# Key/value projection of a decoder layer: plain float32 matmuls in place of three split ones

## The chip, the cores and the metric

The kernel runs on one NeuronCore of one Trainium2 chip. The metric is the time of one execution on the device in microseconds (us), as the median of several runs. Engines are named PE (TensorE; PEld is its weight load), DVE (VectorE), ACT (ScalarE), POOL (GpSimd) and SP (SyncE, which issues the DMAs here).

## The reference

One decoder layer in float32 on x of 32 x 64 tokens (2,048 tokens) of 512 features: a small-headed causal self-attention, a cross-attention against a context of the same size, and a gated feed-forward part with dequantised weights, each behind a layer norm and added to x. The part that matters here is the key and value side of the cross-attention:

```python
k = (key @ Wk).reshape(nb, q_len, KVH, D).transpose(0, 2, 1, 3)     # KVH = 8, D = 128, key = value = ctx
v = (value @ Wv).reshape(nb, q_len, KVH, D).transpose(0, 2, 1, 3)   # Wk, Wv: 512 x 1024 float32
k = k * cos + _rotate_half(k) * sin
```

## The kernel before, in words

The kernel has five stages, each a block that all engines finish before the next: setup, `self_attention`, `cross_keys_values`, `cross_attention`, `feed_forward`. The change touches `cross_keys_values` and one unused semaphore of the setup.

`cross_keys_values` (L758) computes all keys and values of the cross-attention and stores them in DRAM (`k_scratch`, `v_scratch`). It runs over four groups (turns) of 512 tokens. In each turn there are eight "k" steps (one key head each, transposed: 128 features x 512 tokens, over four slices of the 512 inputs), eight "v" steps (128 tokens x 512 value columns, four slices) and four "ct" steps, in which PE transposes the next turn's context tiles (L970) into PSUM. So each turn multiplies 16 x 4 = 64 products of a 128x128 stationary and a 128x512 moving operand, 256 in all. The order is written out by hand in `steps` (L794): v0, k0, k1, k2, v1, k3, v2, ..., k7, v6, v7, and then ct0 to ct3. "rope" steps lie one k step behind.

Operands are float32, but the matmuls read the type F32R. Each operand is therefore held as two F32R tiles: the high half, a copy written as F32R by ACT, and the low half, which DVE computes as the float32 value minus the high half. A product is then three matmuls:

```python
def split3(nc, out, wh, wl, xh, xl, first, last):
    nc.tensor.matmul(out, wh, xh, start=first, stop=False)          # L114
    nc.tensor.matmul(out, wh, xl, start=False, stop=False)          # L115
    return nc.tensor.matmul(out, wl, xh, start=False, stop=last)    # L116
```

The page's lines L114 to L116 are these, for all stages; the stage is told by its tiles (`psK`, `wkx_`, `wvx_`, `ctx_`). The profile writes the stationary operand's name and the moving one's after the arrow in no fixed order.

Weights: SP loads the 4 MB of Wk and Wv in 16 chunks of 256 KB (L843) into a ring of four float32 buffers `stage_kv`. `weights()` on ACT writes the high half of each chunk (L890) and on DVE the low half (L928); chunk c may be loaded when chunk c-4 is split. Both `weights()` loops stand ahead of the loop over turns on their engines. PE waits for `w_lo` (L974, L984).

Context: the four transposed tiles of a turn are written to `ctx_h` by ACT (L898), then to `ctx_l` by DVE (L940). The first v step of a turn waits until all four banks of the ct steps have been read, which is the reading by DVE for `ctx_l`. There are four PSUM banks, used in rotation by `Banks` (L78).

After a k step, ACT swaps the halves of the heads (L904, L905), DVE multiplies by the cosine (L946), POOL the swapped half by the sine (L878), DVE adds (L952), ACT and DVE write the result as two float16 halves (L916, L955), SP stores it (L853). After a v step ACT copies it out (L910), SP stores it (L859).

Of the kernel before, what the change touches and what calls it, by code (L numbers as in the profile page):

```python
# [16 lines left out]
F32 = mybir.dt.float32  # L17
# [8 lines left out]
P = 128  # L26
# [92 lines left out]
def build(nc, io, out):  # L119
# [3 lines left out]
    with outer:  # L123
# [54 lines left out]
        with ExitStack() as ctx:  # L178
# [9 lines left out]
            tab_l = at("tab_l", XT + 28, [1024], F32R)  # L188
            mask_i = at("mask_i", ER + 24, [T], I32)
            psT = [ctx.enter_context(nc.psum_tensor(f"psT{n}", [P, 512], F32)) for n in range(4)]  # L190
            loaded = Signal(nc, ctx, "setup_loaded", step=16)
            pos_in = Signal(nc, ctx, "pos_in", step=16)
            mask_in = Signal(nc, ctx, "mask_in", step=16)
            x_in = [Signal(nc, ctx, f"x_in{q}", step=16) for q in range(GROUPS)]
# [563 lines left out]
def cross_keys_values(nc, at, io, m):  # L758

    WR, XT, ER, F0 = m["WR"], m["XT"], m["ER"], m["F0"]  # L760
    cosx, sinx, ident, kscr, vscr = m["cosx"], m["sinx"], m["ident"], m["kscr"], m["vscr"]
    wk_h = at("wkx_h", WR, [G * KT * P], F32R)
    wk_l = at("wkx_l", WR + 16, [G * KT * P], F32R)
    wv_h = at("wvx_h", ER, [KT * 1024], F32R)
    wv_l = at("wvx_l", ER + 16, [KT * 1024], F32R)
    ct_h = at("ctx_h", XT, [KT * GT], F32R)
    ct_l = at("ctx_l", XT + 8, [KT * GT], F32R)
    cin = at("ctx_in", F0, [4 * D], F32)
    RING = 4
    stage = at("stage_kv", F0 + 8, [RING * 512], F32)  # L770
    t1 = at("t1k", F0 + 16, [2 * GT], F32)
    sw = at("swk", F0 + 20, [2 * GT], F32)
    ks = at("k_out", F0 + 24, [2 * 2 * GT], F16)
# [1 line left out]
    with ExitStack() as ctx:  # L775
# [2 lines left out]
        def sig(name, per, step=1):  # L778
            return Signal(nc, ctx, name, per, step, base=1)

        w_in = [sig(f"k_w_in{r}", 0, 16) for r in range(RING)]
        w_hi, w_lo = sig("k_w_hi", 0), sig("k_w_lo", 0)
        c_in = [sig(f"ctx_in{t}", 1, 16) for t in range(4)]
        s_cp, s_ch, s_cl = sig("k_ctxT_psum", 4), sig("k_ctxT_hi", 4), sig("k_ctxT_lo", 4)
        s_kp, s_sw, s_t1, s_t2, s_r = sig("k_psum", 8), sig("k_swapped", 8), sig("k_cos_term", 8), sig("k_sin_term", 8), sig("k_roped", 8)
        s_rh, s_rl = sig("k_hi", 8), sig("k_lo", 8)
        s_ko = [sig(f"k_stored{r}", 4, 16) for r in range(2)]
# [11 lines left out]

        def readers(use):  # L800
            kind, n, ahead = use
            return {"ct": (s_cl, n), "k": (s_t1, n), "v": (s_v, n)}[kind] + (ahead,)

        bank = Banks(ps, [use for use in steps if use[0] != "rope"], readers)

        def program(eng, step, weights=lambda: None, rstd=lambda: None):

            for use in steps[-4:]:
                step(0, use[0], use[1], use)
            weights()  # L810
            with eng.Fori(0, GROUPS - 1) as i:
                for use in steps:
                    step(i + use[2], use[0], use[1], use)
            rstd()
            for use in steps[:-4]:
                step(GROUPS - 1, use[0], use[1], use)
# [1 line left out]

        chunk_order = [("v", 2 * k) for k in range(KT)] + [("k", g) for g in range(3)]
        chunk_order += [("v", 2 * k + 1) for k in range(KT)] + [("k", g) for g in range(3, G)]  # L820
        chunks = []
        for kind, c in chunk_order:
            cols = slice(c * 512, (c + 1) * 512)
            if kind == "k":
                src = io["wk"].rearrange("(k p) n -> p k n", p=P)[:, :, c * P:(c + 1) * P]
                chunks.append((src, KT, wk_h[:, cols], wk_l[:, cols]))
            else:
                src = io["wv"][(c // 2) * P:(c // 2 + 1) * P, (c % 2) * 512:(c % 2 + 1) * 512]
                chunks.append((src, 1, wv_h[:, cols], wv_l[:, cols]))
        st = lambda c: stage[:, (c % RING) * 512:(c % RING + 1) * 512]  # L830

        @block.sync
        def _(sp):
            start(sp, *c_in, *w_in, *s_ko, *s_vo)
            def load_ctx(tile, t):
                sp.dma_start(cin[:, t * D:(t + 1) * D], io["ctx"][bass.ds(tile * P, P), :]).then_inc(c_in[t].sem, 16)

            for t in range(4):
                load_ctx(t, t)
            for c, (src, a, hi, lo) in enumerate(chunks):  # L840
                sp.wait_ge(w_lo.sem, w_lo.at(0, c - RING))
                dst = st(c) if a == 1 else st(c).rearrange("p (a b) -> p a b", a=a)
                sp.dma_start(dst, src).then_inc(w_in[c % RING].sem, 16)  # L843

            def turn(i, more):
                for n in range(4 if more else 0):
                    sp.wait_ge(s_cp.sem, s_cp.at(i, n))
                    load_ctx((i + 1) * 4 + n, n)
                for kind, n, _ in steps[:-4]:
                    if kind == "rope":  # L850
                        sp.wait_ge(s_rl.sem, s_rl.at(i, n))
                        settle(sp, m)
                        sp.dma_start(kscr[n][:, :, bass.ds(i * GT, GT)],  # L853
                                     ks[:, (n % 2) * 2 * GT:(n % 2 + 1) * 2 * GT].rearrange("p (a t) -> p a t", a=2)
                                     ).then_inc(s_ko[n % 2].sem, 16)
                    if kind == "v":
                        sp.wait_ge(s_v.sem, s_v.at(i, n))
                        settle(sp, m)
                        sp.dma_start(vscr[bass.ds(i * GT + (n // 2) * P, P), (n % 2) * 512:(n % 2 + 1) * 512],  # L859
                                     vs[:, (n % 2) * 512:(n % 2 + 1) * 512]).then_inc(s_vo[n % 2].sem, 16)  # L860

            with sp.Fori(0, GROUPS - 1) as i:
                turn(i, True)
            turn(GROUPS - 1, False)
            for r in range(2):
                sp.wait_ge(s_ko[r].sem, s_ko[r].at(GROUPS, -1))
                sp.wait_ge(s_vo[r].sem, s_vo[r].at(GROUPS, -1))
# [14 lines left out]

        @block.scalar
        def _(act):
            start(act, w_hi, s_ch, s_sw, s_rh, s_v)

            def weights():
                for c, (src, a, hi, lo) in enumerate(chunks):
                    act.wait_ge(w_in[c % RING].sem, w_in[c % RING].at(0, c // RING))
                    nc.scalar.activation(hi, st(c), ACT.Copy).then_inc(w_hi.sem, 1)  # L890

            def step(i, kind, n, use):
                if kind == "ct":
                    act.wait_ge(s_cp.sem, s_cp.at(i, n))

                    act.wait_ge(s_vp.sem, s_vp.at(i, -1))
                    dst = ct_h[:, :].rearrange("p (k t) -> p k t", k=KT)[:, :, n * P:(n + 1) * P]
                    nc.scalar.activation(dst, bank[use][:, :].rearrange("p (k t) -> p k t", k=KT),  # L898
                                         ACT.Copy).then_inc(s_ch.sem, 1)
                if kind == "k":  # L900
                    o = (n % 2) * GT
                    act.wait_ge(s_kp.sem, s_kp.at(i, n))
# [13 lines left out]
                    nc.scalar.activation(ks[:, (n % 2) * 2 * GT:(n % 2) * 2 * GT + GT], t1[:, (n % 2) * GT:(n % 2 + 1) * GT],  # L916
                                         ACT.Copy).then_inc(s_rh.sem, 1)

            program(act, step, weights, lambda: norm.scalar(act))

        @block.vector
        def _(v):
            start(v, w_lo, s_cl, s_t1, s_r, s_rl)

            def weights():
                for c, (src, a, hi, lo) in enumerate(chunks):
                    v.wait_ge(w_hi.sem, w_hi.at(0, c))
                    nc.vector.tensor_tensor(lo, st(c), hi.bitcast(F32), ALU.subtract).then_inc(w_lo.sem, 1)  # L928

            def rstd():  # L930
                for t in range(TILES):
# [1 line left out]
                norm.vector(v)  # L933

            def step(i, kind, n, use):
                if kind == "ct":
                    v.wait_ge(s_ch.sem, s_ch.at(i, n))
                    hi = ct_h[:, :].rearrange("p (k t) -> p k t", k=KT)[:, :, n * P:(n + 1) * P]
                    lo = ct_l[:, :].rearrange("p (k t) -> p k t", k=KT)[:, :, n * P:(n + 1) * P]
                    nc.vector.tensor_tensor(lo, bank[use][:, :].rearrange("p (k t) -> p k t", k=KT), hi.bitcast(F32),  # L940
                                            ALU.subtract).then_inc(s_cl.sem, 1)
                if kind == "k":
                    o = (n % 2) * GT
                    v.wait_ge(s_sw.sem, s_sw.at(i, n))
# [10 lines left out]
                    nc.vector.tensor_tensor(ks[:, 2 * o + GT:2 * o + 2 * GT], t1[:, o:o + GT], ks[:, 2 * o:2 * o + GT],  # L955
                                            ALU.subtract).then_inc(s_rl.sem, 1)

            program(v, step, weights, rstd)

        @block.tensor  # L960
        def _(pe):
            start(pe, s_cp, s_kp, s_vp)

            def step(i, kind, n, use):
# [6 lines left out]
                                                   cin[:, n * D + k * P:n * D + (k + 1) * P], ident[:, :])  # L971
                    last.then_inc(s_cp.sem, 1)
                if kind == "k":
                    pe.wait_ge(w_lo.sem, w_lo.at(0, chunk_order.index(("k", n))))  # L974
                    pe.wait_ge(s_cl.sem, s_cl.at(i, 3))
                    for k in range(KT):
                        c = (n * KT + k) * P
                        last = split3(nc, bank[use][:, :], wk_h[:, c:c + P], wk_l[:, c:c + P],
                                      ct_h[:, k * GT:(k + 1) * GT], ct_l[:, k * GT:(k + 1) * GT], k == 0, k == KT - 1)
                    last.then_inc(s_kp.sem, 1)  # L980
                if kind == "v":
                    t, h = n // 2, n % 2
                    pe.wait_ge(s_cl.sem, s_cl.at(i, t))
                    pe.wait_ge(w_lo.sem, w_lo.at(0, chunk_order.index(("v", 2 * (KT - 1) + h))))  # L984
                    for k in range(KT):
                        c, w = k * GT + t * P, k * 1024 + h * 512
                        last = split3(nc, bank[use][:, :], ct_h[:, c:c + P], ct_l[:, c:c + P],
                                      wv_h[:, w:w + 512], wv_l[:, w:w + 512], k == 0, k == KT - 1)
                    last.then_inc(s_vp.sem, 1)

            program(pe, step)
# [717 lines left out]
```

## Time and profile before

| what | value |
|---|---|
| time, median of 3 runs | 2253.02 us (2252.68 to 2256.31) |
| the profiled execution, its span from first to last instruction | 2252.9 us |
| mean granted TensorE clock | 0.924 of full speed |
| PE busy | 1936.9 us (86%) in 12,512 matmuls |
| DVE, ACT, POOL busy | 1485.5, 885.9, 503.4 us |
| stage `cross_keys_values` | about 545 to 756 us of the span |
| its first and its last product | start at 557.21, end at 750.87 us |

The page divides the span among engines and cuts it into slices; a table of windows gives the busy time of each engine inside a stretch; a timeline lists instructions in order of time with their start and duration. Matmuls are pipelined: the duration of one (0.39 us here) is longer than the distance from one start to the next, and the distance is what a stream of them costs.

### The profile page before, as it was taken

How to read it: one execution, taken by the hardware profiler on the slowest of the kernel's cores; microseconds unless marked ns; L12 is line 12 of the kernel's file. 1: busy time of each engine (PE TensorE's matmuls, PEld its weight loads, DVE VectorE, ACT ScalarE, POOL GpSimd, SP SyncE). 2: the span in 40 equal slices, each digit the busy share in tenths (PEclk: the TensorE clock that was granted, in tenths of full speed). 3: DMA queues.
4: the chain of work that ended last, by engine and by line, in shares of the span. 5: the costliest groups of instructions: out<-in, count | busy, mean ns of one | idle time of the engine just before them, and what ended most of it. 6: DMA issues, size and time to landing. Idle time of an engine off the chain costs nothing. (4 is left out here: it accounts for less than half of the span.)

```text
span 2252.9 us, 35606 instructions
## 1 busy us (share of the span) xinstructions
PE 1936.9 (86%) x12512; PEld 1538.4 (68%) x12512; DVE 1485.5 (66%) x2378; ACT 885.9 (39%) x1595; POOL 503.4 (22%) x502
## 2 busy tenths in 40 slices
PE   4777776766999789999999999999998699999999
PEld 3555555655777567776777777777776488888887
DVE  6697888784555577777777777777777644444443
ACT  2555454653444344444444434444442322222121
POOL 0544343430222122222222222222221000000000
PEclk8868686866999899999999999999999799999999
DMA  5000000002422301101020101111100311111101
GB/s 190 1 2 1 2 1 2 1 2 68 143 98 94 103 29 38 38 27 47 9 65 9 51 23 42 33 37 37 37 19 1 112 57 47 47 47 45 38 0 75
DMA packets 87513, 96.85 MB, mean 43 GB/s; under 512 B 10240, under 2 KB 62592, under 8 KB 87296
## 3 DMA queue, kind: packets, MB, share of 16 engines
q1 hardware_dynamic: 82432, 94.13, 13.0%
q10 hardware_dynamic: 4992, 1.49, 0.3%
q8 instruction: 61, 1.00, 0.2%
q14 instruction: 28, 0.23, 0.0%
HBM read 74.63 MB, written 20.97 MB: 42 GB/s over the span
## 5 line engine op out<-in xcount | busy, mean ns | idle before, releaser
L1343 POOL TENSOR_TENSOR swx<-swx,sinx 128x512 f32<-128x512 f32 x128 | 170.9, 1336 | 361.0 <-ACT swx L1299 361.0
L114 PE MATMUL psX<-wo_h,ot_h 128*128 128x512 f32 x512 | 209.6, 409 | 37.6 <-DVE x_res L1419 37.6
L114 PE MATMUL psX<-xtx_h,wq_h 128*128 128x512 f32 x512 | 215.3, 421 | 3.9 <-issue 3.9
L116 PE MATMUL psX<-xtx_h,wq_l 128*128 128x512 f32 x512 | 202.5, 396 | 0.0
L115 PE MATMUL psX<-xtx_l,wq_h 128*128 128x512 f32 x512 | 201.9, 394 | 0.0
L116 PE MATMUL psX<-wo_h,ot_l 128*128 128x512 f32 x512 | 200.3, 391 | 0.0
L115 PE MATMUL psX<-wo_l,ot_h 128*128 128x512 f32 x512 | 200.1, 391 | 0.0
L114 PE MATMUL psF<-xtf_h,wgu_h 128*128 128x512 f32 x448 | 177.2, 395 | 9.3 <-issue 7.6
L1638 DVE TENSOR_TENSOR hf<-psF,silu 128x512 f32<-128x512 f32 x56 | 38.7, 691 | 213.6 <-PE psF L116 212.3
L115 PE MATMUL psF<-xtf_l,wgu_h 128*128 128x512 f32 x448 | 176.3, 394 | 0.0
L116 PE MATMUL psF<-xtf_h,wgu_l 128*128 128x512 f32 x448 | 176.0, 393 | 0.0
L1307 ACT ACTIVATE q_h<-t1x 128x512 f16<-128x512 f32 x128 | 80.8, 631 | 238.5 <-DVE t1x L1375 238.5
L706 DVE TENSOR_SCALAR qm_h<-qa_h,small 128x256 f16<-128x256 f16 x256 | 152.6, 710 | 0.0
L114 PEld LDWEIGHTS psX<-wo_h,ot_h 128*128 128x128 f32 x512 | 96.3, 188 | 78.0 <-DVE ot_l L1413 36.9
L1381 DVE TENSOR_TENSOR q_l<-t1x,q_h 128x512 f16<-128x512 f32 x128 | 88.6, 692 | 89.2 <-ACT q_h L1307 89.2
L1352 POOL TENSOR_TENSOR pr_x<-pr_x,mx_x 128x512 f32<-128x512 f32 x64 | 66.8, 1043 | 356.7 <-DVE mx_x L1394 356.7
L1369 DVE TENSOR_TENSOR t1x<-psX,cosx 128x512 f32<-128x512 f32 x128 | 88.1, 689 | 82.6 <-ACT swx L1299 82.6
L1312 ACT ACTIVATE pr_x<-pr_x 128x512 f32<-128x512 f32 x64 | 40.4, 631 | 258.7 <-POOL pr_x L1352 258.7
L1375 DVE TENSOR_TENSOR t1x<-t1x,swx 128x512 f32<-128x512 f32 x128 | 136.9, 1070 | 0.0
L114 PEld LDWEIGHTS psX<-xtx_h,wq_h 128*128 128x128 f32 x512 | 97.8, 191 | 30.9 <-issue 11.9
L1419 DVE TENSOR_TENSOR x_res<-psX,x_res 128x512 f32<-128x512 f32 x128 | 87.6, 684 | 41.8 <-PE psX L116 41.8
L116 PEld LDWEIGHTS psX<-xtx_h,wq_l 128*128 128x128 f32 x512 | 97.4, 190 | 22.8
(194 smaller groups left out, 5104.2 us busy)
## 6 DMA issues: line engine op xcount, KB each, us to landing
v_scratch<-v_out SPq DMA_DIRECT2D x32, 256.0 KB, 2.2
k_scratch<-k_out SPq DMA_DIRECT2D x32, 256.0 KB, 2.4
stage_x<-in_wq SPq DMA_DIRECT2D x32, 256.0 KB, 2.7
k_x<-k_scratch SPq DMA_DIRECT2D x32, 256.0 KB, 3.3
v_x<-v_scratch SPq DMA_DIRECT2D x32, 256.0 KB, 3.4
stage_x<-in_wo SPq DMA_DIRECT2D x32, 256.0 KB, 2.9
x_res<-in_x SPq DMA_DIRECT2D x4, 1024.0 KB, 13.6
ctx_in<-in_ctx SPq DMA_DIRECT2D x16, 256.0 KB, 3.5
```

What stands on the lines that cost most here:

```text
L114: nc.tensor.matmul(out, wh, xh, start=first, stop=False)
L115: nc.tensor.matmul(out, wh, xl, start=False, stop=False)
L116: return nc.tensor.matmul(out, wl, xh, start=False, stop=last)
L706: mask_heads(lambda dst, src, h: nc.vector.tensor_scalar(dst, src, h, None, ALU.mult), "qa_h", qm_h, n).then_inc(s_qmh.sem, 1)
L1307: nc.scalar.activation(dst[:, :, n, :], t1[:, (n % 2) * GT:(n % 2 + 1) * GT].rearrange("p (c q) -> p c q", q=S), ACT.Copy).then_inc(s_rh.s ...
L1312: nc.scalar.activation(pr[:, n * 512:(n + 1) * 512], pr[:, n * 512:(n + 1) * 512], ACT.Exp, scale=SCALE_X).then_inc(s_exp.sem, 1)
L1343: nc.gpsimd.tensor_tensor(sw[:, o:o + GT], sw[:, o:o + GT], sinx[:, c:c + GT], ALU.mult).then_inc(s_t2.sem, 1)
L1352: nc.gpsimd.tensor_tensor(v3, v3, mb, ALU.subtract).then_inc(s_sub.sem, 1)
L1369: nc.vector.tensor_tensor(t1[:, o:o + GT], psQ[n % 2][:, :], cosx[:, c:c + GT], ALU.mult).then_inc(s_t1.sem, 1)
L1375: nc.vector.tensor_tensor(t1[:, o:o + GT], t1[:, o:o + GT], sw[:, o:o + GT], ALU.add).then_inc(s_r.sem, 1)
L1381: nc.vector.tensor_tensor(lo, t1[:, o:o + GT].rearrange("p (c q) -> p c q", q=S), hi, ALU.subtract).then_inc(s_rl.sem, 1)
L1419: nc.vector.tensor_tensor(xr(y), psY[n % 2][:, :], xr(y), ALU.add).then_inc(s_xr.sem, 1)
```

## The change

The two-tile forms of the weights and of the transposed context go; each is one plain float32 tile. SP loads the weights right into these tiles, with no ring and no waits. `weights()` on ACT and on DVE is gone, as is DVE's part of the ct step; ACT's copy of the transposed context is kept and writes float32. A product is one `matmul` on plain float32 operands instead of three on F32R halves. The order of steps, the banks and all that follows a product stay.

```diff
-    wk_h = at("wkx_h", WR, [G * KT * P], F32R)
-    wk_l = at("wkx_l", WR + 16, [G * KT * P], F32R)
-    wv_h = at("wvx_h", ER, [KT * 1024], F32R)
-    wv_l = at("wvx_l", ER + 16, [KT * 1024], F32R)
-    ct_h = at("ctx_h", XT, [KT * GT], F32R)
-    ct_l = at("ctx_l", XT + 8, [KT * GT], F32R)
+    wk = at("wkx", WR, [G * KT * P], F32)
+    wv = at("wvx", ER, [KT * 1024], F32)
+    ct = at("ctx_t", XT, [KT * GT], F32)
...
+        wk_in = [sig(f"k_wk_in{r}", 0, 16) for r in range(3)]
+        wv_in = [sig(f"k_wv_in{h}", 0, 16) for h in range(2)]
+        KPART = (0, 0, 0, 1, 1, 2, 2, 2)
...
-            return {"ct": (s_cl, n), "k": (s_t1, n), "v": (s_v, n)}[kind] + (ahead,)
+            return {"ct": (s_ct, n), "k": (s_t1, n), "v": (s_v, n)}[kind] + (ahead,)
...
-            for c, (src, a, hi, lo) in enumerate(chunks):
-                sp.wait_ge(w_lo.sem, w_lo.at(0, c - RING))
-                dst = st(c) if a == 1 else st(c).rearrange("p (a b) -> p a b", a=a)
-                sp.dma_start(dst, src).then_inc(w_in[c % RING].sem, 16)
+            for kind, c in chunk_order:
+                if kind == "k":
+                    sp.dma_start(wk[:, c * 512:(c + 1) * 512].rearrange("p (k n) -> p k n", k=KT),
+                                 io["wk"].rearrange("(k p) n -> p k n", p=P)[:, :, c * P:(c + 1) * P]).then_inc(wk_in[KPART[c]].sem, 16)
+                else:
+                    sp.dma_start(wv[:, c * 512:(c + 1) * 512],
+                                 io["wv"][(c // 2) * P:(c // 2 + 1) * P, (c % 2) * 512:(c % 2 + 1) * 512]).then_inc(wv_in[c % 2].sem, 16)
...
-            def weights():
-                for c, (src, a, hi, lo) in enumerate(chunks):
-                    act.wait_ge(w_in[c % RING].sem, w_in[c % RING].at(0, c // RING))
-                    nc.scalar.activation(hi, st(c), ACT.Copy).then_inc(w_hi.sem, 1)
...
-            def weights():
-                for c, (src, a, hi, lo) in enumerate(chunks):
-                    v.wait_ge(w_hi.sem, w_hi.at(0, c))
-                    nc.vector.tensor_tensor(lo, st(c), hi.bitcast(F32), ALU.subtract).then_inc(w_lo.sem, 1)
...
-                if kind == "ct":
-                    v.wait_ge(s_ch.sem, s_ch.at(i, n))
...
-                    nc.vector.tensor_tensor(lo, bank[use][:, :].rearrange("p (k t) -> p k t", k=KT), hi.bitcast(F32),
-                                            ALU.subtract).then_inc(s_cl.sem, 1)
...
-                        last = split3(nc, bank[use][:, :], wk_h[:, c:c + P], wk_l[:, c:c + P],
-                                      ct_h[:, k * GT:(k + 1) * GT], ct_l[:, k * GT:(k + 1) * GT], k == 0, k == KT - 1)
+                        last = nc.tensor.matmul(bank[use][:, :], wk[:, c:c + P], ct[:, k * GT:(k + 1) * GT],
+                                                start=(k == 0), stop=(k == KT - 1))
...
-                        last = split3(nc, bank[use][:, :], ct_h[:, c:c + P], ct_l[:, c:c + P],
-                                      wv_h[:, w:w + 512], wv_l[:, w:w + 512], k == 0, k == KT - 1)
+                        last = nc.tensor.matmul(bank[use][:, :], ct[:, c:c + P], wv[:, w:w + 512],
+                                                start=(k == 0), stop=(k == KT - 1))
```

PE's waits for `w_lo` become waits for `wk_in` and `wv_in`, those for `s_cl` waits for `s_ct`.

## Rows read from the trace of the kernel before

**Rows 1.** The page, parts 1 and 4: busy time by engine; the chain that ended last.

```profile
PE 1936.9 (86%) x12512; PEld 1538.4 (68%) x12512; DVE 1485.5 (66%) x2378; ACT 885.9 (39%) x1595; POOL 503.4 (22%) x502
...
PE 21%; DVE 1%; issue 0%; ACT 0%; ACTq 0%; DVEq 0%
```

**Rows 2.** Windows of the stage: length, then busy us of PE, PEld, DVE, ACT, POOL.

```profile
572.20:605.00 32.80, 32.77 (x144) 27.10 (x145) 20.34 (x24) 16.82 (x29) 10.31 (x8) 1.00 0.29 106
...
662.00:704.00 42.00, 42.00 (x193) 34.95 (x191) 20.51 (x24) 18.57 (x33) 10.34 (x8) 1.00 0.23 85
```

**Rows 3.** Timeline, PE, turn 1: start, duration; 66 starts apart.

```profile
589.83 0.39 PE L116 MATMUL psK<-wvx_h,ctx_l 128*128 128x512 f32 x1
...
604.79 0.39 PE L116 MATMUL psK<-wvx_h,ctx_l 128*128 128x512 f32 x1
```

**Rows 4.** Timeline of the stage's beginning, all engines.

```profile
553.83 2.51 ACT L890 ACTIVATE wvx_h<-stage_kv 128x512 fp32r<-128x512 f32 x4 [0.70 <-DMA stage_kv<-in_wv]
554.49 2.57 DVE L928 TENSOR_TENSOR wvx_l<-stage_kv,wvx_h 128x512 fp32r<-128x512 f32 x4 [0.63 <-ACT wvx_h L890]
...
557.21 0.76 PE L114 MATMUL psK<-wvx_h,ctx_h 128*128 128x512 f32 x1 [4.71 <-DVE wvx_l L928]
...
562.89 0.43 PE L115 MATMUL psK<-ctx_l,wkx_h 128*128 128x512 f32 x1
...
570.68 0.39 PE L116 MATMUL psK<-ctx_h,wkx_l 128*128 128x512 f32 x1
...
572.23 0.50 PE L114 MATMUL psK<-wvx_h,ctx_h 128*128 128x512 f32 x1 [1.16 <-ACT v_out L910]
```

**Rows 5.** Timeline around the end of turn 1.

```profile
605.02 1.91 PE L970 MATMUL psK<-ident,ctx_in 128*128 128x128 f32 x16
605.10 0.63 ACT L916 ACTIVATE k_out<-t1k 128x512 f16<-128x512 f32 x1 [0.87 <-DVE t1k L952]
...
605.63 0.58 ACT L910 ACTIVATE v_out<-psK 128x512 f32<-128x512 f32 x1
...
606.11 2.05 ACT L898 ACTIVATE ctx_h<-psK 128x512 fp32r<-128x512 f32 x4
...
606.73 2.48 DVE L940 TENSOR_TENSOR ctx_l<-psK,ctx_h 128x512 fp32r<-128x512 f32 x4 [0.28 <-ACT ctx_h L898]
```

**Rows 6.** Timeline, PE, beginning of turn 2; seven starts between the last two.

```profile
609.46 0.47 PE L114 MATMUL psK<-wvx_h,ctx_h 128*128 128x512 f32 x1 [2.53 <-DVE ctx_l L940]
...
611.05 0.63 PE L114 MATMUL psK<-wvx_h,ctx_h 128*128 128x512 f32 x1
...
614.04 0.45 PE L115 MATMUL psK<-ctx_l,wkx_h 128*128 128x512 f32 x1
```

**Rows 7.** Groups by line, PEld and PE, stage's stretch.

```profile
L114 PEld LDWEIGHTS psK<-ctx_h,wkx_h 128*128 128x128 f32 x128 | 24.3, 190 | 5.1
...
L970 PE MATMUL psK<-ident,ctx_in 128*128 128x128 f32 x48 | 5.7, 272 | 0.0
```

**Rows 8.** Groups by line, the engines behind the products, same stretch.

```profile
L952 DVE TENSOR_TENSOR t1k<-t1k,swk 128x512 f32<-128x512 f32 x32 | 41.4, 1295 | 0.0
...
L955 DVE TENSOR_TENSOR k_out<-t1k,k_out 128x512 f16<-128x512 f32 x32 | 22.2, 692 | 23.0 <-ACT k_out L916 23.0
L946 DVE TENSOR_TENSOR t1k<-psK,cosx 128x512 f32<-128x512 f32 x32 | 22.1, 692 | 63.4 <-ACT swk L905 63.4
```

**Rows 9.** Timeline of the stage's end.

```profile
750.48 0.39 PE L116 MATMUL psK<-wvx_h,ctx_l 128*128 128x512 f32 x1
...
751.24 0.58 ACT L910 ACTIVATE v_out<-psK 128x512 f32<-128x512 f32 x1
...
752.15 0.53 SPq L853 DMA_DIRECT2D k_scratch<-k_out  x1
752.79 0.54 SPq L859 DMA_DIRECT2D v_scratch<-v_out  x1
...
756.02 1.78 SPq L1168 DMA_DIRECT2D stage_x<-in_wq  x4
```

More of the change, by code:

```diff
@@ L190, in build @@
             psT = [ctx.enter_context(nc.psum_tensor(f"psT{n}", [P, 512], F32)) for n in range(4)]
-            loaded = Signal(nc, ctx, "setup_loaded", step=16)
             pos_in = Signal(nc, ctx, "pos_in", step=16)
@@ L761, in cross_keys_values @@
     cosx, sinx, ident, kscr, vscr = m["cosx"], m["sinx"], m["ident"], m["kscr"], m["vscr"]
-    wk_h = at("wkx_h", WR, [G * KT * P], F32R)
-    wk_l = at("wkx_l", WR + 16, [G * KT * P], F32R)
-    wv_h = at("wvx_h", ER, [KT * 1024], F32R)
-    wv_l = at("wvx_l", ER + 16, [KT * 1024], F32R)
-    ct_h = at("ctx_h", XT, [KT * GT], F32R)
-    ct_l = at("ctx_l", XT + 8, [KT * GT], F32R)
+    wk = at("wkx", WR, [G * KT * P], F32)
+    wv = at("wvx", ER, [KT * 1024], F32)
+    ct = at("ctx_t", XT, [KT * GT], F32)
     cin = at("ctx_in", F0, [4 * D], F32)
-    RING = 4
-    stage = at("stage_kv", F0 + 8, [RING * 512], F32)
     t1 = at("t1k", F0 + 16, [2 * GT], F32)
@@ L779, in sig @@
             return Signal(nc, ctx, name, per, step, base=1)
-        w_in = [sig(f"k_w_in{r}", 0, 16) for r in range(RING)]
-        w_hi, w_lo = sig("k_w_hi", 0), sig("k_w_lo", 0)
+        wk_in = [sig(f"k_wk_in{r}", 0, 16) for r in range(3)]
+        wv_in = [sig(f"k_wv_in{h}", 0, 16) for h in range(2)]
         c_in = [sig(f"ctx_in{t}", 1, 16) for t in range(4)]
-        s_cp, s_ch, s_cl = sig("k_ctxT_psum", 4), sig("k_ctxT_hi", 4), sig("k_ctxT_lo", 4)
+        KPART = (0, 0, 0, 1, 1, 2, 2, 2)
+        s_cp, s_ct = sig("k_ctxT_psum", 4), sig("k_ctxT", 4)
         s_kp, s_sw, s_t1, s_t2, s_r = sig("k_psum", 8), sig("k_swapped", 8), sig("k_cos_term", 8), sig("k_sin_term", 8), sig("k_roped", 8)
@@ L801, in readers, with program @@
             kind, n, ahead = use
-            return {"ct": (s_cl, n), "k": (s_t1, n), "v": (s_v, n)}[kind] + (ahead,)
+            return {"ct": (s_ct, n), "k": (s_t1, n), "v": (s_v, n)}[kind] + (ahead,)
         bank = Banks(ps, [use for use in steps if use[0] != "rope"], readers)
-        def program(eng, step, weights=lambda: None, rstd=lambda: None):
+        def program(eng, step, rstd=lambda: None):
             for use in steps[-4:]:
                 step(0, use[0], use[1], use)
-            weights()
             with eng.Fori(0, GROUPS - 1) as i:
@@ L820, in cross_keys_values @@
         chunk_order += [("v", 2 * k + 1) for k in range(KT)] + [("k", g) for g in range(3, G)]
[L821 to L830, printed above, removed]
         @block.sync
         def _(sp):
-            start(sp, *c_in, *w_in, *s_ko, *s_vo)
+            start(sp, *c_in, *wk_in, *wv_in, *s_ko, *s_vo)
             def load_ctx(tile, t):
@@ L884, in _ @@
         def _(act):
-            start(act, w_hi, s_ch, s_sw, s_rh, s_v)
-            def weights():
-                for c, (src, a, hi, lo) in enumerate(chunks):
-                    act.wait_ge(w_in[c % RING].sem, w_in[c % RING].at(0, c // RING))
-                    nc.scalar.activation(hi, st(c), ACT.Copy).then_inc(w_hi.sem, 1)
+            start(act, s_ct, s_sw, s_rh, s_v)
             def step(i, kind, n, use):
@@ L896, in step @@
                     act.wait_ge(s_vp.sem, s_vp.at(i, -1))
-                    dst = ct_h[:, :].rearrange("p (k t) -> p k t", k=KT)[:, :, n * P:(n + 1) * P]
+                    dst = ct[:, :].rearrange("p (k t) -> p k t", k=KT)[:, :, n * P:(n + 1) * P]
                     nc.scalar.activation(dst, bank[use][:, :].rearrange("p (k t) -> p k t", k=KT),
-                                         ACT.Copy).then_inc(s_ch.sem, 1)
+                                         ACT.Copy).then_inc(s_ct.sem, 1)
                 if kind == "k":
@@ L917, in step @@
                                          ACT.Copy).then_inc(s_rh.sem, 1)
-            program(act, step, weights, lambda: norm.scalar(act))
+            program(act, step, lambda: norm.scalar(act))
         @block.vector
         def _(v):
-            start(v, w_lo, s_cl, s_t1, s_r, s_rl)
-            def weights():
-                for c, (src, a, hi, lo) in enumerate(chunks):
-                    v.wait_ge(w_hi.sem, w_hi.at(0, c))
-                    nc.vector.tensor_tensor(lo, st(c), hi.bitcast(F32), ALU.subtract).then_inc(w_lo.sem, 1)
+            start(v, s_t1, s_r, s_rl)
             def rstd():
@@ L935, in step @@
             def step(i, kind, n, use):
-                if kind == "ct":
-                    v.wait_ge(s_ch.sem, s_ch.at(i, n))
-                    hi = ct_h[:, :].rearrange("p (k t) -> p k t", k=KT)[:, :, n * P:(n + 1) * P]
-                    lo = ct_l[:, :].rearrange("p (k t) -> p k t", k=KT)[:, :, n * P:(n + 1) * P]
-                    nc.vector.tensor_tensor(lo, bank[use][:, :].rearrange("p (k t) -> p k t", k=KT), hi.bitcast(F32),
-                                            ALU.subtract).then_inc(s_cl.sem, 1)
                 if kind == "k":
@@ L956, in step @@
                                             ALU.subtract).then_inc(s_rl.sem, 1)
-            program(v, step, weights, rstd)
+            program(v, step, rstd)
         @block.tensor
@@ L973, in step @@
                 if kind == "k":
-                    pe.wait_ge(w_lo.sem, w_lo.at(0, chunk_order.index(("k", n))))
-                    pe.wait_ge(s_cl.sem, s_cl.at(i, 3))
+                    pe.wait_ge(wk_in[KPART[n]].sem, wk_in[KPART[n]].at(0, KPART.count(KPART[n]) - 1))
+                    pe.wait_ge(s_ct.sem, s_ct.at(i, 3))
                     for k in range(KT):
                         c = (n * KT + k) * P
-                        last = split3(nc, bank[use][:, :], wk_h[:, c:c + P], wk_l[:, c:c + P],
-                                      ct_h[:, k * GT:(k + 1) * GT], ct_l[:, k * GT:(k + 1) * GT], k == 0, k == KT - 1)
+                        last = nc.tensor.matmul(bank[use][:, :], wk[:, c:c + P], ct[:, k * GT:(k + 1) * GT],
+                                                start=(k == 0), stop=(k == KT - 1))
                     last.then_inc(s_kp.sem, 1)
@@ L982, in step @@
                     t, h = n // 2, n % 2
-                    pe.wait_ge(s_cl.sem, s_cl.at(i, t))
-                    pe.wait_ge(w_lo.sem, w_lo.at(0, chunk_order.index(("v", 2 * (KT - 1) + h))))
+                    pe.wait_ge(s_ct.sem, s_ct.at(i, t))
+                    pe.wait_ge(wv_in[h].sem, wv_in[h].at(0, KT - 1))
                     for k in range(KT):
                         c, w = k * GT + t * P, k * 1024 + h * 512
-                        last = split3(nc, bank[use][:, :], ct_h[:, c:c + P], ct_l[:, c:c + P],
-                                      wv_h[:, w:w + 512], wv_l[:, w:w + 512], k == 0, k == KT - 1)
+                        last = nc.tensor.matmul(bank[use][:, :], ct[:, c:c + P], wv[:, w:w + 512],
+                                                start=(k == 0), stop=(k == KT - 1))
                     last.then_inc(s_vp.sem, 1)
```

## The prediction

> **What bounds the kernel now.** I read the page's busy times first, then a table of windows over the changed stage, then the timeline inside it. The busy times say that PE is the fullest engine [rows 1], but that is an average over five stages; the chain that ended last reaches back over only a fifth of the span and so never comes to this stage [rows 1]. The question has to be put to the stage. There the windows answer: in the middle of a turn PE is busy for 32.77 of 32.80 us and 42.00 of 42.00 us, at clock 1.00, while DVE is at about half and ACT at 0.45 to 0.5 [rows 2]. So inside a turn nothing but PE sets the pace. The work before and behind this stage is untouched and each stage is a block of its own, so what the stage gains or loses the kernel gains or loses.
>
> The timeline gives the price of a product. Between the two rows of [rows 3] lie 66 starts in 14.96 us, 0.2267 us each (the 0.39 us printed is one matmul's own length, and they overlap). A product of three is 0.680 us. The stage from its first product (557.21) to the end of its last (750.48 + 0.39 = 750.87) takes 193.7 us [rows 4, 9], made of:
>
> - 768 matmuls x 0.2267 = 174.1 us;
> - three turn ends at 4.4 us from the first transpose to the next product (605.02 to 609.46 [rows 5, 6]; the other two look the same within 0.2), 13.1 us;
> - the cold start: 13 matmuls between 557.21 and 562.89, 5.7 us for 2.9 us of work at full clock, 2.7 us lost [rows 4];
> - one more such stretch after the first turn end, 7 matmuls in 2.99 us, 1.4 us lost [rows 6]: 0.427 us each, which is 512 columns at 1.2 GHz, the lower level;
> - 1.3 us between 570.68 and 572.23, beyond one start's 0.23, in which PE waits for ACT's copy of v0, late because ACT still stands in `weights()` [rows 4];
> - a rest of 1.1 us.
>
> **The change, part by part.**
>
> *The products, which decide.* 768 F32R matmuls go, 256 plain float32 ones come. Their price stands nowhere in the trace: the only plain float32 operands that PE reads there are those of the transposes. So bounds. One F32R matmul is one pass of 512 columns through the array, 0.2267 us, and a plain one could be no cheaper: 0.227 us. The transposes come next: 16 in 1.91 us, 0.119 us for 128 columns [rows 5]; four times that for 512 columns is 0.478 us. The upper side comes from what the split itself tells. The kernel keeps low halves because an F32R operand doesn't hold all bits of a float32, so the array takes a part of the bits in one pass. If the engine does inside one instruction what `split3` does by hand, it splits each operand in two and has high x high, high x low, low x high, and low x low: the kernel leaves the fourth out, an instruction that promises float32 has no reason to. That is four passes. Priced at 4 x 0.2267 a product costs 0.907 us. Priced at 4 x 512 columns at the full clock (half of the 0.427 us of the lower level, 0.2133) plus the 0.0133 us that the F32R matmul takes beyond it, once instead of four times, 0.867 us; with no such addition, 0.853 us. I take the middle of 0.907 and 0.867, 0.887 us, because the trace can't say whether the addition belongs to a pass or to an instruction. I choose four passes over the transposes' rate because a transpose only moves numbers through the array and needs no partial products of halves.
>
> The Trainium skill, page "FP8 and Floating Point Precision", section "TensorE Precision Notes", says that true FP32 takes four passes through the array, for the four products of high and low halves. By that rule the stage's products are 4/3 of what they were; by the transposes' rate they would be 0.70 of it. The transposes are no witness against it either, if one goes by the page "TensorE: Matmul & The Clock Gate", section "Terms", where the transpose mode is called four times faster for FP32. No row here shows a plain float32 product.
>
> So products: 256 x 0.887 = 227.1 us (from 218.4 to 232.2), where 174.1 stood: **+53.0 us** (+44.3 to +58.1). This needs the weight loads hidden. Now a load takes 0.19 us beside a matmul every 0.227 us and costs nothing [rows 7]. With 0.887 us of passes there is room for two loads of that length.
>
> *Turn ends.* DVE's low half of the context goes (0.69 us each, 2.48 us in the row of four [rows 5]). What is late next is ACT: the copy of v7, then four context copies, 2.05 us. Before, ACT's v7 copy was also held up by the k_out copy at 605.10; with products of 3.5 us a step the rope of k7 is done before v7 ends, so it starts about 0.3 us sooner. Chain: v7 copy from 605.3, context copies 605.8 to 607.9, PE at 608.1 (0.25 us behind, as it now stands behind DVE's end at 609.21). The turn end costs 3.1 us instead of 4.4: **-3.8 us** for three. Zero if something else holds PE, so 0 to -4.5.
>
> *Weights.* 16 ACT copies and 16 DVE subtractions go. Beside running PE they cost nothing; they cost ahead of the first product and in the one stall. The first product waits for DVE's fourth subtraction (to 557.06), while ACT began each copy 0.63 us behind the last from 553.83, so the fourth chunk had landed by 555.72 [rows 4]. PE may start at about 555.7: **-1.5 us**. At most -3.2 (if all landed by 553.8), at least 0: SP now issues 12 further chunks at once, and should those share the transfer engines with the first four, these land later. The first k step needs three more chunks; it comes 3.5 us or, at the lower clock, 6.8 us later, which I take to be time enough. The stall of **-1.3 us** goes, as ACT is free for v0's copy.
>
> *The clock.* PE idles from the block's start as before, so the first 5.7 us again run at 1.2 GHz. What is lost is half of that time, whatever a product consists of: 0 difference. The second dip (1.4 us) may stay or go, and may come at another turn end, which is shorter now: 0, within 1.4 both ways.
>
> *Stage end.* SP's last k store is issued at 752.15 and the v store behind it at 752.79, 1.9 us after PE's end [rows 9]. The k7 rope will be done early, the v copy starts 0.1 us behind PE and its store is issued about 0.8 us behind: **-1.1 us** (0 to -1.2).
>
> *Nothing:* the setup's unused semaphore; POOL's and DVE's rope work, which stays and has more time per turn.
>
> Sum: 53.0 - 3.8 - 1.5 - 1.3 - 1.1 = **+45.3 us**. On the profiled execution's span of 2252.9 us that is 2298.2; the median of the runs is 2253.0, so the same number serves. I predict **2298 us**, 2.0% slower.
>
> **Rivals.**
>
> *A plain product runs at the transposes' rate* (0.478 us). For it: the only plain float32 rows. Against: no partial products in them. 256 x 0.478 = 122.4, -51.7, and with the small terms (-7.7) 2193.5 us. This is the rival on the other side; it turns the sign where a product costs less than 0.71 us (174.1 + 7.7 over 256).
>
> *One pass*, 0.227 us: 58 us of PE. Then PE no longer sets the pace. DVE needs 8 x (1.30 + 0.69 + 0.69) = 21.4 us a turn [rows 8], ACT about as much. A turn of some 25 us, 100 in all for 193.7: about 2157 us. Against it: the low halves would never have been worth anything.
>
> *Three passes inside the instruction*: the products cost what they do now, only the small terms count, -7.7: 2245 us.
>
> *The weight loads show.* If the array has to take the high and the low weights between passes with nothing under way, each product gets 0.19 or 0.38 us on top: +49 or +97, 2347 to 2395 us. Against: every load in this stage lies beside a matmul now [rows 7].
>
> *The clock stays at its lower level in the float32 products*: 4 x 0.427 = 1.71 us each, 437 us, some 2508 us. Against: PE stays as full as before, and before it held 1.00.
>
> **How the numbers follow.** Four passes with hidden loads 0.82; the transposes' rate 0.04; one pass 0.03; three passes 0.03; loads that show 0.06; the low clock 0.02. The first has its bounds in the terms: below, 0.853 us a product (-8.7) and the start at its best and the dip gone (-3), 2286; above, 0.907 (+5.1) and the turn ends, start and stage end giving nothing (+6.4), 2310. I take the range a little further up, to 2318, to hold a load that shows in a small part (0.03 us a product is 8 us), and down to 2285. A difference under 0.2% (4.5 us) can't be told from none. Slower by more: 0.82 + 0.06 + 0.02 = 0.90, of which I give 0.01 to "within"; faster: 0.04 + 0.03 + 0.03 = 0.10.
>
> **What would show it.** In the new profile: plain matmuls of the stage about 0.89 us apart, or groups of passes that add up to it; PE busy throughout a turn at clock 1.00; turns of 64 x 0.887 + 3.1 = 59.9 us where 49 stood; the first product before 556; nothing of DVE between ACT's context copies and the first v product; the stage some 45 us longer and all other stages as long as now. The prediction is wrong if the distance between products is anything else than 0.85 to 0.93 us: 0.01 us there is 2.6 us of the time.

## The result, and the profile after

The changed kernel takes 2287.06 us (median of 4 runs, 2285.27 to 2290.07) against 2253.35 us of the kernel before on the same chip (median of 4, 2252.68 to 2256.31): ratio 1.015, 95% interval 1.0136 to 1.0164. It is slower by 34 us. The forecast was 2298 us in a range of 2285 to 2318, so the result lies 2 us inside the lower edge. Its profiled execution spans 2286.4 us, 33.5 more than that of before.

Where the time lies, by windows of the kernel after (length, then busy us and instructions of PE, PEld, DVE, ACT, POOL, then clock, DMA share, GB/s): the stages around `cross_keys_values`, and one stretch within a turn.

```profile
0.00:545.00 545.00, 369.16 (x4160) 298.91 (x4160) 430.23 (x802) 266.38 (x539) 194.64 (x214) 0.77 0.07 21
545.00:790.00 245.00, 232.33 (x576) 106.37 (x576) 83.77 (x114) 84.22 (x146) 40.60 (x32) 0.97 0.29 103
790.00:2286.00 1496.00, 1376.90 (x7520) 1082.98 (x7520) 949.82 (x1430) 525.55 (x894) 268.09 (x256) 0.98 0.13 40
...
577.09:604.56 27.47, 27.47 (x66) 12.16 (x64) 10.62 (x12) 9.18 (x16) 5.07 (x4) 1.00 0.23 83
```

Within the turn PE is again busy all the time at clock 1.00, as in [rows 2], and DVE is busy for 0.39 of the window, where the two windows of [rows 2] have 0.62 and 0.49. PEld is at 0.44, where it was at 0.83: the loads became fewer. From SP's first context load to its first load of the next stage the stage takes 244.2 us (545.04 to 789.22) where it took 210.5 (545.56 to 756.02): +33.7 us. The rest of the kernel moved by 0.2 us.

The groups of the products from 560 to 780 us, which answer to [rows 7] and show what a plain matmul is made of (the window cuts off the first and last v records):

```profile
L948 PE MATMUL psK<-ctx_t,wkx 128*128 128x512 f32 x256 | 113.8, 592 | 0.0
L957 PE MATMUL psK<-wvx,ctx_t 128*128 128x512 f32 x237 | 106.5, 593 | 3.2 <-ACT ctx_t L879 3.2
L948 PEld LDWEIGHTS psK<-ctx_t,wkx 128*128 128x128 f32 x255 | 48.5, 190 | 61.0 <-issue 61.0
```

The k steps issue 128 products, and the profile has 256 matmul records and as many loads for them. A plain float32 matmul is two records, each with a load of its own of 0.19 us. The timeline gives their distance (start, duration):

```profile
573.66 3.60 PE L948 MATMUL psK<-ctx_t,wkx 128*128 128x512 f32 x8
...
601.12 3.60 PE L948 MATMUL psK<-ctx_t,wkx 128*128 128x512 f32 x8
```

From 573.66 to 601.12 lie 64 records: 0.4291 us each, 0.858 us a product, against 0.680 for the three F32R matmuls of [rows 3]. At 2.4 GHz 0.4267 us is 1,024 cycles, twice 512 columns, and 0.0025 us are left over. Two records take the time of 4 x 512 columns: the cost of four passes. The rows don't tell whether a record is two passes of 512 columns or one at half the speed.

The stage's beginning, first turn end and stage end, which answer to [rows 4, 5, 9]:

```profile
546.83 1.85 SPq L828 DMA_DIRECT2D wvx<-in_wv  x4
...
553.93 6.16 PE L957 MATMUL psK<-wvx,ctx_t 128*128 128x512 f32 x8 [2.21 <-DMA wvx<-in_wv]
...
559.92 10.46 PE L948 MATMUL psK<-ctx_t,wkx 128*128 128x512 f32 x24
...
570.23 3.60 PE L957 MATMUL psK<-wvx,ctx_t 128*128 128x512 f32 x8
...
611.42 1.91 PE L940 MATMUL psK<-ident,ctx_in 128*128 128x128 f32 x16
611.62 0.60 ACT L891 ACTIVATE v_out<-psK 128x512 f32<-128x512 f32 x1 [0.94 <-PE psK L957]
...
612.14 2.07 ACT L879 ACTIVATE ctx_t<-psK 128x512 f32<-128x512 f32 x4
...
614.45 3.67 PE L957 MATMUL psK<-wvx,ctx_t 128*128 128x512 f32 x8 [1.11 <-ACT ctx_t L879]
617.96 10.46 PE L948 MATMUL psK<-ctx_t,wkx 128*128 128x512 f32 x24
```

The timeline of the stage's end:

```profile
778.50 7.03 PE L957 MATMUL psK<-wvx,ctx_t 128*128 128x512 f32 x16
...
785.56 0.60 ACT L891 ACTIVATE v_out<-psK 128x512 f32<-128x512 f32 x1 [1.02 <-PE psK L957]
786.25 0.34 SPq L845 DMA_DIRECT2D v_scratch<-v_out  x1
789.22 1.79 SPq L1138 DMA_DIRECT2D stage_x<-in_wq  x4
```

Nothing stands between the first products any more (no stall after k2, at 570.23), the turn end takes 3.0 us (611.42 to 614.45), and behind it the records come at full clock (3.51 us for eight, where [rows 6] had a stretch at half of it).

### The profile page after: what moved, and what is told of

It is laid out like the page before. It is cut to its first block and busy times, and to the rows that moved or that the text cites. A ratio compares the mean times of both kernels' runs of the same rounds, so it can differ in the third digit from the quotient of the medians.

```text
span 2286.4 us, 35032 instructions
## 1 busy us (share of the span) xinstructions
PE 1978.4 (87%) x12256; PEld 1488.3 (65%) x12256; DVE 1463.8 (64%) x2346; ACT 876.2 (38%) x1579; POOL 503.3 (22%) x502
## 5 line engine op out<-in xcount | busy, mean ns | idle before, releaser
L957 PE MATMUL psK<-wvx,ctx_t 128*128 128x512 f32 x256 | 117.3, 604 | 5.4 <-ACT ctx_t L879 3.2
```

Of the source, the lines that this page charges most:

```text
L957: last = nc.tensor.matmul(bank[use][:, :], ct[:, c:c + P], wv[:, w:w + 512], start=(k == 0), stop=(k == KT - 1))
```

## The experiments

All kernels are edits of one of the two in `cross_keys_values` alone. A stage's length below is that from SP's first context load to its first load of the next stage, in the profiled execution; before it is 210.5, in the changed kernel 244.2 us.

### e1: the plain product alone

```diff
-    wk_h = at("wkx_h", WR, [G * KT * P], F32R)        # likewise wv_h and ct_h
+    wk_h = at("wkx_h", WR, [G * KT * P], F32)
...
-                        last = split3(nc, bank[use][:, :], wk_h[:, c:c + P], wk_l[:, c:c + P],
-                                      ct_h[:, k * GT:(k + 1) * GT], ct_l[:, k * GT:(k + 1) * GT], k == 0, k == KT - 1)
+                        last = nc.tensor.matmul(bank[use][:, :], wk_h[:, c:c + P], ct_h[:, k * GT:(k + 1) * GT],
+                                                start=(k == 0), stop=(k == KT - 1))
```

Expected: 

> The kernel before with its ring, all its splitting on ACT and DVE and its waits, but the high tiles are plain float32 (so the low halves are computed, come out as zero and are read by nobody) and a product is one plain matmul. My theory: the changed kernel's +33.7 us are +45.6 us of products (256 x (0.858 - 0.680)) less some 11 us of small terms (start, stall, turn ends, stage end). Here the products pay in full, the turn ends and the start stay as before but for v7's copy, the stall of v0's copy goes: +42 to +45, 2295 to 2298 us, 8 to 11 us above the changed kernel. Rival: the small terms come from the slower products themselves (everything behind PE has more time), not from the splitting that went; then this kernel takes the changed kernel's 2287 us.

Measured: 2294.62 us against 2250.76, ratio 1.0183 (1.0166 to 1.02); stage 251.8 us, +41.4. By the traces it is 7.6 us above the changed kernel, by the two ratios 0.33% or 7.4 us. So the products alone cost more than the whole change, and most of what offsets them (7.6 of 11.9 us) is the splitting that went. All three figures lie just under what I had expected (+42 to +45, 2295 to 2298 us, 8 to 11 us above): some of the small terms come with slower products whether the splitting goes or not, as the stall, which goes here too. Where the splitting costs can be read in this kernel's rows: the first turn end is 4.1 us and its product waits for the low half of the context; the second is the same.

```profile
612.16 1.91 PE L970 MATMUL psK<-ident,ctx_in 128*128 128x128 f32 x16
616.23 5.37 PE L987 MATMUL psK<-wvx_h,ctx_h 128*128 128x512 f32 x8 [2.16 <-DVE ctx_l L940]
...
677.01 5.37 PE L987 MATMUL psK<-wvx_h,ctx_h 128*128 128x512 f32 x8 [2.16 <-DVE ctx_l L940]
```

The eight records take 5.2 us here instead of 3.5 (to 621.44, where the k steps begin): a clock dip like that of [rows 6], and a second one behind the second turn end. The third, after a wait of 1.98 us, has none. So 3.4 of the 7.6 us are dips.

### e2: four F32R passes

```diff
+                        last = nc.tensor.matmul(bank[use][:, :], wk_l[:, c:c + P], ct_l[:, k * GT:(k + 1) * GT],
+                                                start=False, stop=(k == KT - 1))
```

(and the same for v, each behind `split3`, which no longer closes the sum).

Expected: 

> The kernel before with the fourth product, low x low, added: four F32R matmuls where there were three. My theory: one F32R matmul is one pass at 0.227 us, a fourth adds 256 x 0.2267 = 58 us, less 2 to 3 us of stall and stage end: 2307 to 2309 us. A product then takes 0.907 us, 0.049 us more than the plain one, so the addition of 0.013 us beyond 512 columns at full clock is F32R's own, once for each matmul. Rival: the addition is a property of changing operands in split3's order and shrinks with the fourth: a product of 0.87 to 0.88 us, 2298 to 2302 us.

Measured: 2308.49 us, ratio 1.0252 (1.0235 to 1.0269); stage 263.9 us, +53.4. The theory's 2307 to 2309 holds. Beside e1 it has the same splitting, the same waits and as many clock dips (two), and its stage is 12.1 us longer; 256 x (4 x 0.2267 - 0.858) is 12.5. In its timeline the four matmuls of a product start 0.227 us apart, as the three did. Four passes written by hand in F32R cost 0.907 us, the plain matmul's own four 0.858.

### e3 and e4: narrower plain matmuls

```diff
+                    for j, k in [(j, k) for j in range(0, 512, 256) for k in range(KT)]:      # e4: 128
+                        c = (n * KT + k) * P
+                        last = nc.tensor.matmul(bank[use][:, j:j + 256], wk[:, c:c + P], ct[:, k * GT + j:k * GT + j + 256],
+                                                start=(k == 0), stop=(k == KT - 1))
```

Expected of e3: 

> The changed kernel with each plain matmul cut in two of 256 columns (four matmul records per product where there are two now). By columns: each record streams its columns twice, 512 cycles at 2.4 GHz and 0.0025 us, 0.216 us; a product 0.863 us, the kernel 2288 us. If the load of the weights (0.19 us beside each) sets a floor of 0.227 us as I suspect of the F32R matmuls: 0.907 us a product, +12.5 us, 2299 to 2300 us.

Expected of e4: 

> The changed kernel with each plain matmul cut in four of 128 columns (eight records per product). By columns alone a record takes 256 cycles, 0.107 us and 0.0025: 0.873 us a product, 2291 us. If loads set a floor, it shows here: at the transposes' 0.119 us, 0.955 us a product, +25 us, 2312 us; at 0.227 us, 1.81 us a product, +245 us, 2532 us. I expect the 0.119 us.

Measured: e3 2288.56 us, ratio 1.0169 (1.0149 to 1.0188), stage 245.7 us, 1.5 above the changed kernel; e4 2301.05 us (one run), stage 253.9 us, 9.7 above. The timeline of e3, PE, within a turn:

```profile
571.09 3.62 PE L951 MATMUL psK<-ctx_t,wkx 128*128 128x256 f32 x16
574.54 3.62 PE L963 MATMUL psK<-wvx,ctx_t 128*128 128x256 f32 x16
```

The same view of e4:

```profile
588.48 3.74 PE L963 MATMUL psK<-wvx,ctx_t 128*128 128x128 f32 x32
592.06 3.74 PE L951 MATMUL psK<-ctx_t,wkx 128*128 128x128 f32 x32
```

A record of 256 columns comes every 0.2158 us (3.45 over 16 by the two rows), which is 512 cycles and 0.0025 again, with the same load of 0.19 us beside it: no floor of 0.227. A record of 128 columns comes every 0.1117 us (3.57 over 32), 0.005 beyond its 256 cycles. My expected 0.119 us (2312 us) was too much; by columns alone I had 2291. The loads, each 0.19 us long, follow one another at the same 0.1117 us. So there is no floor of 0.119 or 0.227; whether loads cause the further 0.0025 us isn't shown. But for these additions the price of a plain matmul goes by four times its columns down to 128. A plain 128-column product takes 2 x 0.1117 = 0.223 us where a transpose of the same size takes 0.119 [rows 5] in a single record. So a product costs 1.9 times as much as a transpose of its size, and the transposes' rate doesn't price it.

### e5: what the small terms are worth without plain matmuls

The context halves are kept twice, the ct steps stand in the turn, turns are written out, the last eight weight chunks are split between the steps of turn 0.

```diff
         for n in range(2, 8):
             steps += [("k", n, 0), ("rope", n - 1, 0), ("v", n - 1, 0)]
+            if n >= 4:
+                steps += [("ct", n - 4, 1)]
         steps += [("rope", 7, 0), ("v", 7, 0)]
-        steps += [("ct", t, 1) for t in range(4)]
...
+    ct_h2 = [at(f"ctx_h{b}", XT + 16 * b, [KT * GT], F32R) for b in range(2)]
+    ct_l2 = [at(f"ctx_l{b}", XT + 8 + 16 * b, [KT * GT], F32R) for b in range(2)]
...
+            weights(0, 8)
+            after = {("v", 0): (8, 10), ("k", 0): (10, 12), ("k", 1): (12, 13), ("k", 2): (13, 14), ("v", 1): (14, 15),
+                     ("k", 3): (15, 16)}
+            for i in range(GROUPS):
```

Expected: 

> The kernel before with its three F32R matmuls, but the halves of the transposed context are kept twice, the four ct steps stand inside the turn behind v3 to v6, the loop over turns is written out, and ACT and DVE split the last eight weight chunks between the steps of turn 0. Theory: what the turn ends and the stall cost can be had without plain matmuls: three turn ends fall from 4.4 us to 1.9 us of transposes (-7.5), the clock dip behind the first goes (-1.4), the stall goes (-1.3): 2243 us, 0.4% faster than before. Rival: the transposes inside the turn wait for banks, or the longer program costs fetches: 2250 us or more.

Measured: 2241.53 us against 2251.53, ratio 0.9949 (0.9931 to 0.9966); stage 198.1 us, -12.4. Faster: 10.0 us by the medians, as expected, and a little more by the stage. Each ct step now costs PE the 0.36 us to the next product, 1.4 us a turn where I had counted 1.9, and nothing behind it waits:

```profile
581.99 0.60 PE L991 MATMUL psK<-ident,ctx_in 128*128 128x128 f32 x4
582.35 0.48 PE L114 MATMUL psK<-ctx_h,wkx_h 128*128 128x512 f32 x1
```

### e6 and e7: float16 halves

```diff
-    wk_h = at("wkx_h", WR, [G * KT * P], F32R)        # likewise the other five
+    wk_h = at("wkx_h", WR, [G * KT * P], F16)
```

Expected of e6 (on the kernel before): 

> The kernel before with the halves held as float16 instead of F32R, three float16 matmuls per product. Theory: the 0.013 us that an F32R matmul takes beyond its 512 columns goes with its weight load; with a shorter load a matmul takes 0.216 us: 768 x 0.011 = 8.4 us, 2245 us. Rival: the addition is the same for all types, or the load isn't its cause: 2253 us.

Expected of e7 (on e5): 

> Both edits of the two runs before: double context with F32R, and float16 halves. Theory: they add up: 2235 us, 0.8% faster than before. Rival: as PE gets faster within a turn another engine begins to hold it; then less than the sum.

Measured: e6 2248.59 us against 2251.53, ratio 0.9984 (0.9973 to 0.9995), stage 206.2 us, -4.2. The matmuls got as fast as expected: 26 distances from 584.73 to 590.34 are 0.2158 us each.

```profile
584.73 0.38 PE L114 MATMUL psK<-wvx_h,ctx_h 128*128 128x512 f16 x1
...
590.34 0.38 PE L116 MATMUL psK<-wvx_h,ctx_l 128*128 128x512 f16 x1
```

The weight load beside the last of these, in PEld's timeline:

```profile
590.34 0.10 PEld L114 LDWEIGHTS psK<-wvx_h,ctx_h 128*128 128x128 f16 x1
```

But half of the 8.4 us was given back around the turns: 3.0 us waited for ACT's copy of v0 instead of 1.2, the turn ends grew from 4.4, 4.4, 4.3 to 5.8, 4.7, 4.5 us (in the first, the last four transposes wait 1.0 us for ACT's copy of a v step, which still holds their bank), and behind the first and the second turn end 14 and 8 matmuls ran at the lower level of the clock, 2.9 and 1.7 us lost, where the kernel before lost 1.4 once. Why the clock fell oftener here the rows don't tell. e7 shows the same edit where PE has no such waits: 2232.08 us, ratio 0.9903 (0.9885 to 0.9922), stage 189.2 us, 8.9 less than e5. There the 768 x 0.011 = 8.4 us arrive, as far as single profiles can tell, and behind the cold start no stretch at the lower level is left. It beats both kernels: by the ratios 1.0% under the one before and 2.4% under the changed one (0.9903 over 1.015). float16 holds a smaller range of exponents than float32; no run here uses values that would need more.

### e8, e9, e10: what bounds the stage when products are cheap

e8 is the kernel before with `wk_h` x `ct_h` (and the same for v) alone; the low halves are computed and left out. e9 is the same on e5, e10 is e9 with eight PSUM banks. A run of e8 itself with eight banks gave no result.

```diff
-        ps = [ctx.enter_context(nc.psum_tensor(f"psK{n}", [P, 512], F32)) for n in range(4)]
+        ps = [ctx.enter_context(nc.psum_tensor(f"psK{n}", [P, 512], F32)) for n in range(8)]
```

Expected of e8: 

> The kernel before with one F32R matmul per product, high x high, the low halves computed but left out of the sum. It shows where PE stops being what bounds the stage: DVE needs 21.4 us a turn, ACT about as much, PE 14.5 and the turn end. Theory: turns of 25 us, about 2160 us (2150 to 2170). Rival: the chain of a k step (copy, sine, sum, copy, low half, some 5 us) isn't hidden and the turn takes over 30 us: 2180 us or more.

Measured: 2226.54 us (one run), stage 184.5 us, only 26 under the kernel before. My 2160 us failed by 66 us; what came is the rival, 2180 us or more with the chain of a k step not hidden. The timeline of one pair of a k and a v step (all but PEld):

```profile
615.70 0.59 ACT L904 ACTIVATE swk<-psK 64x512 f32<-64x512 f32 x1
616.30 0.59 ACT L905 ACTIVATE swk<-psK 64x512 f32<-64x512 f32 x1
...
616.92 0.69 DVE L946 TENSOR_TENSOR t1k<-psK,cosx 128x512 f32<-128x512 f32 x1 [0.53 <-ACT swk L905]
...
617.53 1.36 DVE L952 TENSOR_TENSOR t1k<-t1k,swk 128x512 f32<-128x512 f32 x1
...
618.93 0.63 ACT L916 ACTIVATE k_out<-t1k 128x512 f16<-128x512 f32 x1 [2.04 <-DVE t1k L952]
619.46 0.58 ACT L910 ACTIVATE v_out<-psK 128x512 f32<-128x512 f32 x1
...
620.07 0.59 ACT L904 ACTIVATE swk<-psK 64x512 f32<-64x512 f32 x1
```

The next pair starts 4.37 us after this one. ACT copies for k n, then stands 2.04 us for DVE, which multiplies for k n and only then sums for k n-1. No engine is full, as the window of a whole turn shows:

```profile
607.00:648.00 41.00, 25.72 (x82) 16.62 (x83) 23.21 (x28) 20.44 (x36) 10.20 (x8) 0.79 0.37 129
```

PE's granted clock is 0.79 in this turn, so part of its 25.7 us was spent at the lower level. In the pair above the clock was 1.00 (615.70 to 620.07), PE was busy for 1.2 us, and the pair still took 4.37. By these rows it is the hand-written order that binds ACT and DVE to each other; no run changes that order. One more thing stands in the chain: DVE's sum (L952) takes 1.36 us beside POOL's product of the next step, and 0.68 us at 749.99 in the kernel before, where POOL does nothing. Why isn't tested.

Expected of e9: 

> The kernel with double context and written-out turns, with one F32R matmul per product (high x high; the low halves are computed and left out of the sum), four PSUM banks. It is the base for the run with eight banks. In the run with high halves only and the old turn ends a pair of a k and a v step took 4.37 us where PE needs 1.8. Theory: the pair is a chain over ACT and DVE (swapped copy of k n, cosine product of k n, sum of k n-1, k_out of n-1, copy of v n-1); it stays 4.4 us, and the context copies, now in four of the pairs, add to those: 2200 to 2215 us.

Expected of e10: 

> The same with eight PSUM banks in place of four. Theory of the chain over ACT and DVE: more banks don't shorten it, the time of the run with four banks within 5 us. Rival: PE waits for banks and the engines behind it wait for PE: with eight banks the pair falls toward ACT's 2.4 us and the kernel by 30 us or more.

Measured, one run each: e9 2213.03 us (expected 2200 to 2215), e10 2212.17 us; stages 170.8 and 171.4 us. The rival of 30 us is out: PE waiting for banks isn't what holds the stage. A pair in e10 still takes 4.36 us (ACT's swapped copies start at 614.64 and 619.00).

## Why the prediction was right, and what was off

**Mechanism.** Right in what decides: a plain float32 product costs the time of four passes with its loads hidden, against three, and PE sets the pace within a turn before and after. This was argued from the split, and against the only plain float32 rows at hand, the transposes; e4 shows that those rows had no bearing. The Trainium skill's rule (page "FP8 and Floating Point Precision", section "TensorE Precision Notes") is that true FP32 takes four passes, high and low halves each with each. The trace agrees in the amount, 0.858 us for a product, and in two loads per product; what each pass multiplies no row can show. The size was off: every term that missed did so to the same side, and the range held the result because its lower end was built with the price of no addition at all.

**Term by term**, predicted and read from the two traces:

| term | predicted us | measured us |
|---|---|---|
| products, 256 x (price - 0.680) | +53.0 | +45.6 |
| turn ends, 3 | -3.8 | -4.2 (3.0, 3.0, 2.8 where 4.4, 4.4, 4.3 stood) |
| first product, counted from the stage's first load | -1.5 | -2.8 (11.65 to 8.89) |
| stall of v0's copy | -1.3 | -1.3 |
| clock dip behind the first turn end | 0 | -1.4 |
| from the last product's end to the next stage's first load | -1.1 | -1.5 (5.15 to 3.69) |
| sum | +45.3 | +34.4; the stages' lengths give +33.7 |

**The mis-sized term** is the first: a product at 0.887 us, measured 0.858, 7.4 us of the 11 that I was over. I had taken the middle between an addition of 0.0133 us per pass and one per instruction. Both were borrowed from F32R, and e2, e3 and e6 show that it isn't a property of a pass but of F32R's matmul: at the same 512 streamed column times it takes 0.2267 us, float16 and the plain 256-column record 0.2158. The lowest of my bounds, no addition (0.853), was the nearest. The load's length doesn't explain F32R's 0.011 us more either: the plain records carry the same 0.19 us load and don't pay it. What does stays open. The other 3.5 us are the start (1.3), the dip (1.4) and the turn ends and stage end (0.4 each).

**Small terms.** Those that were given a sign had the right one. The start gained more because four chunks had landed at 553.9, 7.1 us after the first was issued; that twelve more were queued behind didn't hold them up in a way that shows. The dip went. The forecast had left it open within 1.4 us. A shorter wait at the turn end fits, but the length of the wait alone doesn't decide: the kernel before waits 2.52 and 2.34 us at its other two turn ends and has no dip there, e1 has two behind 2.16 us. The stage begins between 542.1 us (e3) and 547.6 us (e4) of the single profiles, which is why stage lengths are compared here. These too carry a term of the clock: the cold start cost 2.7 and 2.6 us in the profiles of the kernel before and of the changed one, and 1.5 to 2.2 in those of e1 to e7. So a difference of 1 to 2 us between two stages need not be the edit's.

**Rivals.** None came in the changed kernel, but two of their prices were wrong. The turn of 25 us at one pass left out the chain over ACT and DVE: e8's pair of steps takes 4.37 us, 35 a turn before the turn end. By that floor the transposes' rate (8 x 0.478 = 3.8 us a pair) would not have given 2193 us but, by an estimate, about e8's 2226 less the 8 us of small terms. The point from which the sign turns, 0.71 us a product, lies above the floor (0.55) and stands.

## What to carry to other kernels

On a stage that PE bounds, count streamed column times: a plain float32 matmul is four times its columns, three split matmuls are three, and what the splitting costs beside (7.6 us by e1, at the stage's start and turn ends) must exceed the fourth pass (45.6 us). In this kernel those waits could be saved without the fourth pass, by a second buffer and another order (e5). Before crediting a faster PE, find the next floor in the order of steps, not in busy shares: in e8 no engine was above 63%, and of the 116 us of matmuls taken out (512 x 0.2267) the stage gave back only 26.

## What the runs showed of the hardware that was not expected

- A plain float32 matmul is two records, each with its load of 0.19 us and 0.4291 us apart at 512 columns, 0.2158 at 256, 0.1117 at 128.
- F32R with 512 columns comes every 0.2267 us, float16 every 0.2158; the loads are 0.19 and 0.10 us. The Trainium skill, page "TensorE: Matmul & The Clock Gate", section "Weight-path perf modes", has the fast weight load on for types other than FP32. The 0.10 us of float16 and the 0.19 us of plain float32 agree with it; F32R's 0.19 us puts it with float32. The load's length doesn't make F32R's distance, as e3 has the long load at 0.2158 us.
